# Linear attention layers: the second variance moved in front of the second scores of the other pair

## The edit

The order within the interleaved step is altered: `b[5]` (`var1` of the pair that finishes its layer) is given in front of `a[4]` (`scores1` of the other pair) instead of behind it. The three engines that follow `lane_parts` all take the new order.

```diff
-                yield from (a[1], b[1], a[2], b[2], b[3], a[3], b[4], a[4], b[5], a[5])
+                yield from (a[1], b[1], a[2], b[2], b[3], a[3], b[4], b[5], a[4], a[5])
```

## The computation

```python
def _layer(src, Wq, bq, Wk, bk, Wv, bv, Wo, bo, g1, be1, W1, bf1, W2, bf2, g2, be2):
    Q, K, V = ...                       # (s, b, 8 heads, 16)
    phiQ = jax.nn.elu(Q) + 1.0
    phiK = jax.nn.elu(K) + 1.0
    context = jnp.einsum('sbhd,sbhe->bhde', phiK, V)
    out = jnp.einsum('sbhd,bhde->sbhe', phiQ, context)
    denom = jnp.einsum('sbhd,bhd->sbh', phiQ, phiK.sum(0))
    out = out / (denom[..., None] + EPS_ATTN)
    out = out.reshape(s, b, d) @ Wo + bo
    out = _layernorm(src + out, g1, be1)
    ffn = jax.nn.relu(out @ W1 + bf1) @ W2 + bf2
    return _layernorm(out + ffn, g2, be2)
```

## Baseline

| | |
|---|---|
| median of 3 runs | 1372.94 us (1372.44 to 1379.47) |
| the profiled execution | 1372.26 us, its span 1370.5 us |
| TensorE matmul busy | 1164.1 us, 85% |
| VectorE busy | 769.6 us, 56% |
| ScalarE busy | 679.3 us, 50% |
| GpSimd busy | 301.9 us, 22% |
| granted TensorE clock, mean | 0.922 |
| chain that ended last | TensorE 64%, VectorE 15%, ScalarE 8% |

### One profiled run, no edit

How to read it: one execution, slowest core, us unless ns; L and a number is a source line. 1 busy time by engine, 2 the same in 40 slices (tenths; PEclk the granted TensorE clock), 3 DMA queues, 4 the chain that set the end, 5 groups by cost and what they waited for, 6 DMA issues and landing times.

```text
span 1370.5 us, 33114 instructions
## 1 busy us (share of the span) xinstructions
PE 1164.1 (85%) x13172; PEld 809.8 (59%) x13173; DVE 769.6 (56%) x1571; ACT 679.3 (50%) x1127; POOL 301.9 (22%) x337
## 2 busy tenths in 40 slices
PE   5798898879999988868689889979899886999982
PEld 3454554545555556867355555546555555999981
DVE  2766666565565642635457567476666545444445
ACT  3666656434555545634345445534544544565540
POOL 1302022102222140142412112011123403304206
PEclk9999998888999997989689999989999997999995
DMA  7000000021000001132500000000001001212213
GB/s 274 18 0 1 1 0 0 1 104 36 2 2 2 2 18 31 49 84 55 200 3 20 2 20 19 2 20 1 20 15 31 17 10 47 70 46 75 63 39 91
DMA packets 42030, 51.02 MB, mean 37 GB/s; under 512 B 8464, under 2 KB 36112, under 8 KB 40624
## 3 DMA queue, kind: packets, MB, share of 16 engines
q1 hardware_dynamic: 37296, 39.77, 9.0%
q0 software_dynamic: 4608, 9.45, 2.5%
HBM read 31.93 MB, written 17.27 MB: 36 GB/s over the span
## 4 chain that ended last, share of the span: by engine, by line
PE 64%; DVE 15%; ACT 8%; POOL 5%; issue 5%; DMA 2%; DVEq 0%; ACTq 0%; SPq 0%; POOLq 0%
PE ps L718 35%; PE ps L1076 6%; PE ps L1249 3%; PE ps L1128 3%; POOL big L642 2%; DVE big L2124 2%; PE ps L796 2%; ACT big L1287 2%; PE ps L786 2%; PE ps L1246 2%; PE ps L992 2%; POOL big L608 2%; PE ps L989 2%; PE ps L975 2%; PE ps L1003 1%
## 5 line engine op out<-in xcount | busy, mean ns | idle before, releaser
L718 PE MATMUL ps<-big 16*64 16x64 f32 (+6 forms) x5616 | 322.4, 284 | 23.9 <-ACT big L1287 9.0
L718 PEld LDWEIGHTS ps<-big 16*64 16x64 f32 (+4 forms) x5616 | 269.4, 160 | 86.9 <-ACT big L1287 40.9
L718 PE MATMUL ps<-big,cst 128*128 128x376 f32 (+3 forms) x400 | 165.6, 541 | 43.7 <-ACT big L1380 25.2
L718 PEld LDWEIGHTS ps<-big,cst 128*128 128x128 f32 x400 | 75.6, 211 | 104.5 <-ACT big L1380 34.1
L1287 ACT ACTIVATE big<-ps 128x744 f32<-128x744 f32 (+1 forms) x96 | 75.6, 787 | 87.1 <-PE ps L718 86.0
L1076 PE MATMUL ps<-big 128*128 x832 | 113.0, 279 | 5.2 <-DVE big L1928 2.9
L1583 DVE TENSOR_REDUCE big<-ps 128x2 f32<-128x742 f32 (+1 forms) x96 | 88.6, 928 | 48.3 <-PE ps L718 36.1
L2124 DVE TENSOR_TENSOR big<-ps,cst 128x768 f32<-128x768 f32 x64 | 58.3, 953 | 97.1 <-PE ps L718 97.1
L718 PE MATMUL ps<-big,lay 128*128 128x376 f32 x256 | 102.2, 537 | 12.6 <-DVE big L2145 7.4
L1451 ACT ACTIVATE big<-big 128x1024 f32 (+1 forms) x104 | 92.7, 892 | 39.6 <-PE ps L718 25.3
L642 POOL DMA_INDIRECT big<-slot_y,slot_no x72 | 68.0, 945 | 187.7 <-DMA slot_y<-big 167.0
(11 more groups left out here) (227 smaller groups left out, 1971.9 us busy)
## 6 DMA issues: line engine op xcount, KB each, us to landing
big<-slot_x SPq DMA_DIRECT2D x26, 256.0 KB
slot_y<-big SPq DMA_DIRECT2D x26, 256.0 KB
lay<-in_lay SPq DMA_DIRECT2D x8, 581.0 KB, 3.8
slot_x<-h_all SPq DMA_DIRECT2D x4, 1024.0 KB, 13.3
big<-in_w SPq DMA_DIRECT2D x2, 2048.0 KB, 10.6
big<-in_xcol SPq DMA_DIRECT2D x8, 289.8 KB
big<-in_wa SPq DMA_DIRECT2D x1, 2048.0 KB, 8.0
big<-in_wb SPq DMA_DIRECT2D x1, 2048.0 KB, 12.5
```

Of the source, the lines that this page charges most:

```text
L718: return mm(out, w, x, start=True, stop=True)
```

## On the chip

Run time went up by 4.0%.

The changed kernel took 1431.17 us (median of 6 runs, 1420.81 to 1434.15) against 1372.69 us for the kernel before in the same rounds (1365.44 to 1379.47). The ratio is 1.0397, with a 95% interval of 1.0367 to 1.0427: it is 58 us, or 4%, slower. The forecast was slower, at 1411 us with a range to 1420; the sign held and the size did not.

The account below looks back on a forecast made before the run. The prediction took TensorE to bound the layer stage, with the mask wait last before the outputs. From 1372.9 us, it added 42 us for later outputs and took off a 4 us credit: 1411 us, range 1399 to 1420 us.

Parts of the forecast that it names:

- where the path runs: Layer stage: TensorE's outputs wait for VectorE's masks, which the change puts behind the normalisation of both lanes.
- 3.0 us a task: Start of the outputs: about 817.8 instead of 814.85 us, in 14 of 16 tasks, 42 us in all.
- what becomes earlier is not awaited: Layer's output: it comes earlier without gain, since the projections reading it stand behind the outputs on TensorE.
- idle time as something that gives back: TensorE before the outputs: 3 us idle may let instructions arrive, shrinking 14.1 us of gaps inside them; 4 us credited.
- opposite case: Outputs' 14.1 us of gaps vanish and idle time lifts the clock: about 1373 us; chance of within 0.5% 0.03.

## Looking back

### Why the prediction was right in sign and too small in size

**The main cause.** The loss of 58.5 us (1372.69 to 1431.17 us) has two parts, a longer path of about 37 us and a lower clock of about 20 us. First, VectorE works in the order of the parts. With the variance in front, its four passes of layer norm stand ahead of the masks of the second scores, and TensorE's own scores start later too. The outputs need those masks, and in 14 of 16 tasks they start 5.76 instead of 3.10 us behind the down projection: 14 x 2.66 = 37 us. Second, TensorE stands idle 3.0 us in front of the outputs, against 0.45 us before, and its clock falls from 1.00 to 0.50 to 0.57 for the outputs and part of the projections behind them. Beside the experiments the changed kernel took 57.3 us more than the kernel before, so about 20 us are left to the clock. That the clock is what slows these matmuls is shown by filling the idle time: with ten products of constants in it, which nobody reads, the outputs started just as late but ran at 1.00, and the kernel took 1403.72 us beside 1432.93 us for the changed kernel. These 29 us are more than the 20 because the products also did away with slow spells and gaps that the kernel before had (4.0 and 3.9 us).

**Right: where the path runs.** The prediction took TensorE to be held by the masks ahead of the outputs, and VectorE's normalisation to move onto that path. The orders tried one engine at a time show it. With TensorE's order alone changed, so that VectorE kept the masks first, the kernel took 1404.46 us (1375.59 for the kernel before beside it) and the outputs started 4.67 us behind the down projection. With VectorE's alone changed, it took 1450.82 us and they started 7.14 us behind it.

**Nearly right: 3.0 us a task.** The prediction had the outputs start 3.0 us later in each of 14 tasks, 42 us in all; its own rows add up to 2.94. The trace after shows 2.66 us. Each of three small steps came about 0.1 us sooner than the rows of before had it: the variance began 0.17 us ahead of the down projection's modelled end and not 0.07; from there to the last scale and shift it was 4.15 us and not 4.23; and the masks began 0.09 us ahead of that pass's end. So the term was 14 x 2.66 = 37 us, and not 42.

**Right: what becomes earlier is not awaited.** The projections that read the layer's output still stand behind the outputs, and nothing was gained there: in the profiled executions of before and after they start right behind the outputs, with no idle time before them.

**Wrong: idle time as something that gives back.** The prediction credited 4 us to the idle time, because instructions might arrive in it, and in its opposite case let the idle time lift the granted clock. The credit itself was about right: the gaps inside the outputs fell from 15.9 us to 11.2 us in one profiled execution of the changed kernel and to 13.5 us in another, though two executions of one program differing by 2.3 us leave room for luck in that. The clock went the other way. The step that failed is the missing term of the sum: the matmuls behind a longer wait were priced by rows at the full clock. The output matmuls took 47.0 to 47.6 us instead of 37.5, the group of matmuls that holds the projections 110.0 to 116.4 instead of 102.2. So the term that the sum left out measured 17.9 us in one of the two executions and 23.7 us in the other, and 20 us by the medians. The rows to see it by were in the trace of before: behind four of the eight gaps of about 2 us inside the outputs, the projections took 4.2 to 4.5 us, and 2.8 us in nearly all other tasks. Closer still, the outputs of the first task waited 1.92 us for their masks there and took 2.93 us, at a granted clock of 0.50, against 2.11 us at 1.00 in tasks that waited 0.45 us.

**Two levels of the clock.** In one task of the changed kernel, behind the 3.0 us of waiting and a gap of 1.55 us inside the outputs, the projections ran at 0.50 for their first 2 us, at 0.72 in the next and at 1.00 behind that, so a value between is the mean of a stretch that holds both. The Trainium skill, page "TensorE: Matmul & The Clock Gate", section "What's actually happening", lists two states, 1.2 and 2.4 GHz, and says that the throttled one is the default and activity releases it. The trace agrees on the two levels. In the same task the first 144 output matmuls read 1.00 in the kernel before and 0.57 after, with the same matmuls in another order of parts. The section "Loop structure matters more than you think" of that page says that whether matmuls stay at the full rate is decided by the loop nest; here the order of the parts within one pass of the loop was enough.

**What stays open.** The split between clock and path is good to a few microseconds only: the 20 us are what the path leaves over, the runs of the changed kernel alone spread over 18.5 us, and the kernel with the added products also lost slow spells that the kernel before had. Why the clock fell behind some waits of 1.9 us and not behind others was not found. The gaps of about 2 us inside the outputs have no waiter in the trace. That they are late instructions is a guess which no run here tested.

### What to carry to other kernels

When one order of parts drives several engines, a swap moves work in each engine's queue: price the engine that feeds the next wait, and put what TensorE needs next ahead of what nobody waits for. Price a new wait of TensorE twice, once for its length and once for the matmuls behind it at the half clock; here the second was about 20 us beside 37. Look in the trace of before for matmuls of one shape that take different times, as they can show what a gap does to the clock.

### What the runs showed of the hardware

- The granted clock fell already behind waits of 1.9 us, but not always. With TensorE's order alone changed, one task's outputs ran at 0.50 and another's at 1.00 behind the same 1.92 us. Behind waits of 3.0 us the 14 output stages of one execution of the changed kernel were all slowed; in a second execution, one with a gap in it took 1.72 us up to the gap, against 1.65 at the full clock. Behind waits of 0.45 to 0.59 us such a stage took 2.1 to 2.3 us where it had no gap, near the 2.1 us of the full clock.
- The loss by time of waiting: waits of 0.45, 1.9, 3.0 and 4.5 us went with medians of 1375.59, 1404.46, 1432.93 and 1450.82 us. Taking off the path (14 tasks times 1.57, 2.66 and 4.04 us) leaves 7, 20 and 19 us. What the path leaves over, mostly the clock's price, was thus no larger behind 4.5 us than behind 3.0 us.
- The time of the same program went with its mean granted clock: 1420.81 us at 0.906, 1424.95 at 0.902, 1434.15 at 0.896 and 1439.27 at 0.889.
- Work that nobody needs made the changed kernel faster: 35.0 us of products of constants, put where TensorE waited, took 29.2 us off.
